# Start of a four-stage transformer block: ScalarE's table before its two weight loads, 20 fillers instead of 22, and new orders of work on five engines

**Profile.** One profiled execution on the slowest core, in us unless ns is written; L12 is line 12 of the kernel. 1 busy time (PEld: TensorE's weight loads), 2 busy tenths in 40 slices (PEclk: granted clock), 3 DMA queues, 4 the chain that ended last, 5 costly groups with the idle time before them and its releaser, 6 DMA issues.

```text
span 87.3 us, 1928 instructions; the slowest of 8 cores (86.5 to 87.3 us)
## 1 busy us (share of the span) xinstructions
PE 77.3 (88%) x676; PEld 52.3 (60%) x676; DVE 67.3 (77%) x219; ACT 44.5 (51%) x106; POOL 22.8 (26%) x60
## 2 busy tenths in 40 slices
PE   5999999999999696998999796999999999877850
PEld 3788899897878475754666332344444645664730
DVE  4465499999999896949999894988986475687840
ACT  2422889553521405583165950999688897004210
POOL 7242372624005306330445002001211060032000
PEclk9999999999999999999999999999999999999999
DMA  0933999960000000000003271000000000000011
GB/s 18 247 94 76 263 186 266 293 203 6 0 0 8 4 0 0 0 0 0 0 4 73 64 196 43 4 8 0 4 0 2 2 8 0 0 0 0 0 60 60
DMA packets 3409, 4.78 MB, mean 55 GB/s; under 512 B 264, under 2 KB 2888, under 8 KB 3144
## 3 DMA queue, kind: packets, MB, share of 16 engines
q1 hardware_dynamic: 3112, 4.14, 18.4%
q10 hardware_dynamic: 288, 0.53, 3.1%
HBM read 3.58 MB, written 0.26 MB: 44 GB/s over the span
## 4 chain that ended last, share of the span: by engine, by line
PE 49%; DVE 28%; SPq 5%; ACT 5%; issue 4%; DMA 3%; POOL 2%; DVEq 0%; POOLq 0%
DVE neg_max L1205 10%; PE gen L593 8%; PE p_o L943 7%; SPq L353 4%; DMA stack<-parts 3%; PE p_max L882 3%; PE p_score L920 2%; PE p_score L593 2%; PE gen L856 2%; DVE f_gh L1165 2%; PE p_o L856 2%; PE gen L683 2%; PE gen L920 1%; PE p_max L683 1%; PE p_max L593 1%
## 5 line engine op out<-in xcount | busy, mean ns | idle before, releaser
L1205 DVE TENSOR_REDUCE neg_max<-p_max 128x2 f32<-128x512 f32 x32 | 20.3, 685 | 2.8 <-PE p_max L882 2.6
L882 PE MATMUL p_max<-stack 64*128 64x256 bf16 x64 | 11.1, 274 | 2.4 <-DVE neg_max L1205 1.4
L577 ACT ACTIVATE prob<-p_score 128x512 f32<-128x512 f32 x22 | 12.3, 599 | 1.2 <-PE p_score L920 0.9
L412 POOL TENSOR_TENSOR ln_rstd<-ln_v,minus_half 128x2 f32<-128x2 f32 x8 | 5.7, 711 | 16.5 <-DVE ln_v L987 11.9
L882 PEld LDWEIGHTS p_max<-stack 64*128 64x128 bf16 x64 | 3.4, 94 | 9.2 <-DVE neg_max L1205 5.9
L943 PE MATMUL p_o<-prob,v_ones 128*32 128x256 f32 x128 | 8.4, 384 | 0.0
L593 PE MATMUL gen<-zeros 128*128 128x256 bf16 x43 | 6.9, 340 | 1.1 <-DVE zeros L961 1.1
L920 PE MATMUL p_score<-stack 64*128 64x256 bf16 x44 | 7.6, 272 | 0.0
L518 ACT ACTIVATE gated<-gated 128x256 f32<-128x256 f32 x14 | 5.9, 423 | 2.3 <-DVE gated L1073 1.6
L593 PEld LDWEIGHTS gen<-zeros 128*128 128x128 bf16 x43 | 5.2, 122 | 2.5 <-DVE zeros L961 1.1
L577 ACT ACTIVATE prob<-gen 128x512 f32<-128x512 f32 x10 | 6.0, 595 | 1.3 <-PE p_score L920 0.8
(11 more groups left out here) (225 smaller groups left out, 179.4 us busy)
## 6 DMA issues: line engine op xcount, KB each, us to landing
select<-in_select SPq DMA_DIRECT2D x1, 1536.0 KB, 12.8
late<-in_late SPq DMA_DIRECT2D x1, 1062.5 KB, 8.5
stack<-parts SPq DMA_DIRECT2D x6, 128.0 KB, 2.4
early<-in_early ACTq DMA_DIRECT2D x1, 257.5 KB, 3.5
x_in<-in_x SPq DMA_DIRECT2D x2, 128.0 KB, 4.8
values<-in_values ACTq DMA_DIRECT2D x1, 256.0 KB, 6.0
out<-x SPq DMA_DIRECT2D x2, 128.0 KB, 1.9
masks<-in_masks SPq DMA_DIRECT2D x1, 128.0 KB, 2.2
```

The lines of the kernel that those rows point to most:

```text
L412: pool.tensor_tensor(m["rstd"][:, :], m["v"][:, :], minus_half[:, :], ALU.pow).then_inc(s["rstd_done"].sem, 1)
L577: act.activation(prob[:, n % BATCH, :, :], p_score[head % 3][:, 0, :].rearrange("p (a t) -> p a t", a=2), ACT.Exp, scale=float(HD) ** -0.5 ...
L882: mm = pe.matmul(p_max[use % 2][:, 0, a * T:(a + 1) * T], q_stack[c][rows, p, a * P:(a + 1) * P], k_stack[c][rows, p, :], start=True, stop ...
L1205: dve.tensor_reduce(neg_max[:, at.c, :, half, n // 2], p_max[use % 2][:, 0, :].rearrange("p (a s) -> p a s", a=TILES), X, ALU.max, negate= ...
```

**Old kernel.**

| what | value |
|---|---|
| measured time, median of 2 runs | 90.69 us (90.47 to 90.91) |
| the profiled execution's own time | 89.12 us |
| its span on the slowest core (core 5) | 87.3 us (the others 86.5 and up) |
| granted clock of PE, all cores | 0.993 to 1.000 |
| PE busy | 77.3 us (88%) |
| DVE busy | 67.3 us (77%) |
| ACT busy | 44.5 us (51%) |
| chain that ended last, by engine | PE 49%, DVE 28%, SP queue 5%, ACT 5%, DMA 3% |
| DMA read | 3.58 MB, mean 55 GB/s |

**Reference program.**

```python
x = L0_attn_a_hidden_state                      # 16 x 256 x 128, f32
x = x + _L0_attn_a_ref(_layernorm(x), ...)      # gated linear attention (a scan over 256 steps)
x = x + _L0_ffn_ref(_layernorm(x), ...)         # base + routed low-rank experts, top 2 of 8
x = x + _L0_attn_b_ref(_layernorm(x), ...)      # softmax attention, 16 heads of 8, rope
x = x + _L0_ffn_ref(_layernorm(x), ...)         # the same ffn weights again

def _reference_tuple_inner(hidden_state, Wq, bq, Wk, bk, Wv, bv, Wg, bg, Wo, bo):
    q = hidden_state @ Wq + bq
    k = jax.nn.sigmoid(hidden_state @ Wk + bk)
    g = jax.nn.sigmoid(hidden_state @ Wg + bg)
    v = hidden_state @ Wv + bv
    # state = state * g[:, :, None] + k[:, :, None] * v[:, None, :];  o = q @ state
    out = outs @ Wo + bo
```

**Modification.** ACT now waits for the zeros, runs one Tanh on a column of them into an unused tile, which loads its table, and only then issues the loads of `early` and `values`. SP's loads of x stay first in its list. The fillers are placed anew: 20 instead of 22 at the start, and 1 instead of 21 ahead of the first turn. The lists of all engines are reordered; each holds the same steps as before.

```diff
@@ ORDER, sync
-x_load.0 x_load.1 place0.1 shift0.0 place1.1 place3.1 place4.1 place2.1 place5.1 shift1.0
+x_load.0 x_load.1 place0.1 place1.1 place3.1 shift0.0 place4.1 place2.1 place5.1 shift1.0
@@ ORDER, scalar
-ln1_norm.0 ln1_xT.0 vo_out.0 tg.0 ln1_norm.1 tk.0 q_out.0 ln1_xT.1 scale1.0 scale2.0 tk.1 scale4.0 tg.1 scale8.0
+ln1_norm.0 ln1_xT.0 ln1_norm.1 vo_out.0 tg.0 ln1_xT.1 q_out.0 tk.0 tg.1 scale1.0 scale2.0 scale4.0 tk.1 q_out.1
...
@@ ORDER, tensor
-ln1_T.0 vo.0 zg.0 zk.0 q.0 v.0 ln1_T.1 lev0.0 zk.1 lev1.0 zg.1 q.1 lev2.0 v.1 lev4.0 lev8.0 lev0.1 lev16.0 lev32.0
-lev64.0 lev1.1 lev128.0 y.0 lev2.1 lev4.1 ln2_T.0 f1_routed.0 lev8.1 lev16.1 lev32.1 lev64.1 lev128.1 y.1 f1_ghT.0
+ln1_T.0 vo.0 zg.0 ln1_T.1 q.0 zk.0 zg.1 zk.1 lev0.0 lev1.0 q.1 lev2.0 v.0 v.1 lev4.0 lev0.1 lev1.1 lev8.0 lev2.1
+lev16.0 lev32.0 lev64.0 lev128.0 y.0 lev4.1 lev8.1 lev16.1 lev32.1 ln2_T.0 lev64.1 f1_routed.0 lev128.1 y.1 f1_base.0
...
@@ ORDER, vector
-ln1_stats.0 ln1_norm.0 ln1_stats.1 g.0 ln1_norm.1 k.0 v_out.0 qm.0 scale1.0 diag.0 scale2.0 keep1.0 scale4.0 k.1
+ln1_stats.0 ln1_norm.0 ln1_stats.1 ln1_norm.1 g.0 qm.0 k.0 scale1.0 g.1 scale2.0 diag.0 scale4.0 keep1.0 k.1
...
@@ WARM
-    "start": (22, 0), "ln1_T": (21, 0), "zg": (2, 0), "lev2": (0, 3), "ln2_T": (10, 0), "f1_routed": (4, 6), "ln3_T":
-    (6, 0), "bq": (4, 0), "max1": (0, 1), "wo": (0, 8), "ln4_T": (0, 11), "f2_routed": (0, 4), "f2_ghT": (0, 3),
+    "start": (20, 0), "ln1_T": (1, 0), "lev1": (1, 0), "q": (0, 1), "lev128": (1, 0), "lev8": (0, 2), "lev16": (0, 5),
+    "lev64": (0, 1), "y": (0, 3), "f1_ghT": (4, 0), "f1_routed": (0, 5), "ln3_T": (11, 0), "max4": (1, 0), "max9": (2,
+    0), "score3": (1, 0), "max3": (0, 1), "wo": (0, 10), "ln4_T": (0, 9), "f2_routed": (0, 4), "f2_ghT": (0, 3),
@@ build
+        idle = sb("idle", [P, 1])
@@ block.scalar
+            act.wait_ge(zeros_ready.sem, 1)
+            act.activation(idle[:, :], zeros[:, 0:1], ACT.Tanh)
             act.dma_start(loaded["early"][:, :], dram["early"]).then_inc(early_loaded.sem, 16)
             act.dma_start(loaded["values"][:, :], dram["values"]).then_inc(values_loaded.sem, 16)
             act.wait_ge(early_loaded.sem, 16)
```

More of the change, by code:

```diff
@@ L62 @@
 ORDER = {
-    "sync": """x_load.0 x_load.1 place0.1 shift0.0 place1.1 place3.1 place4.1 place2.1 place5.1 shift1.0 shift2.0 shift0.1 shift1.1
+    "sync": """x_load.0 x_load.1 place0.1 place1.1 place3.1 shift0.0 place4.1 place2.1 place5.1 shift1.0 shift2.0 shift0.1 shift1.1
 shift2.1 store.0 store.1""",
-    "gpsimd": """row_order.1 ln1_rstd.0 ln1_rstd.1 tot1.0 tot2.0 tot4.0 tot8.0 tot16.0 tot32.0 tot1.1 tot2.1 tot4.1 tot8.1 tot16.1
-tot32.1 x1b.0 ln2_rstd.0 ln2_rstd.1 x1b.1 ln3_rstd.0 rot_q.0 rest_q.0 lo_q.0 ln3_rstd.1 rot_q.1 rest_q.1 shift0.0
@@ L67 @@
[L67 to L76, removed]
@@ L77 @@
-lev64.0 lev1.1 lev128.0 y.0 lev2.1 lev4.1 ln2_T.0 f1_routed.0 lev8.1 lev16.1 lev32.1 lev64.1 lev128.1 y.1 f1_ghT.0
[L78 to L85, removed]
-f2_out.1""",
-    "vector": """ln1_stats.0 ln1_norm.0 ln1_stats.1 g.0 ln1_norm.1 k.0 v_out.0 qm.0 scale1.0 diag.0 scale2.0 keep1.0 scale4.0 k.1
@@ L88 @@
[L88 to L92, removed]
+    "gpsimd": """ln1_rstd.0 ln1_rstd.1 tot1.0 tot2.0 tot1.1 tot2.1 tot4.0 tot8.0 tot16.0 tot32.0 tot4.1 tot8.1 tot16.1 x1b.0 tot32.1
@@ new lines @@
+ln2_rstd.0 x1b.1 ln2_rstd.1 row_order.1 ln3_rstd.0 rot_q.0 rest_q.0 lo_q.0 ln3_rstd.1 shift0.0 rot_q.1 rest_q.1 lo_q.1
+shift1.0 shift2.0 shift0.1 shift1.1 shift2.1 x3b.0 ln4_rstd.0 ln4_rstd.1 x3b.1""",
+    "scalar": """ln1_norm.0 ln1_xT.0 ln1_norm.1 vo_out.0 tg.0 ln1_xT.1 q_out.0 tk.0 tg.1 scale1.0 scale2.0 scale4.0 tk.1 q_out.1
+scale8.0 scale16.0 scale32.0 scale1.1 scale2.1 scale4.1 scale64.0 att.0 scale8.1 scale16.1 scale32.1 ln2_xT.0
+scale64.1 f1_exp.0 att.1 f1_ghT_out.0 ln2_xT.1 ln3_norm.0 f1_exp.1 ln3_xT.0 hi_q.0 f1_ghT_out.1 wo_rows.1 hi_k.0
@@ new lines @@
+mid_q.0 mid_k.0 stack0.0 ln3_norm.1 ln3_xT.1 stack1.0 stack2.0 hi_k.1 hi_q.1 mid_k.1 mid_q.1 shift0.0 stack3.0
+shift1.0 score0.0 score1.0 score2.0 score3.0 score4.0 score5.0 shift2.0 score6.0 score7.0 score8.0 score9.0 score10.0
+score11.0 shift0.1 score12.0 score13.0 score14.0 score15.0 score0.1 score1.1 score2.1 shift1.1 score3.1 score4.1
+score5.1 score6.1 score7.1 shift2.1 score8.1 score9.1 score10.1 score11.1 ln4_xT.0 score12.1 score13.1 score14.1
+score15.1 f2_exp.0 ln4_xT.1 f2_ghT_out.0 f2_exp.1 f2_ghT_out.1""",
+    "tensor": """ln1_T.0 vo.0 zg.0 ln1_T.1 q.0 zk.0 zg.1 zk.1 lev0.0 lev1.0 q.1 lev2.0 v.0 v.1 lev4.0 lev0.1 lev1.1 lev8.0 lev2.1
@@ new lines @@
+lev16.0 lev32.0 lev64.0 lev128.0 y.0 lev4.1 lev8.1 lev16.1 lev32.1 ln2_T.0 lev64.1 f1_routed.0 lev128.1 y.1 f1_base.0
+f1_ghT.0 f1_out.0 ln2_T.1 f1_routed.1 ln3_T.0 bq.0 bqs.0 f1_ghT.1 bk.0 bks.0 wo_rows.1 f1_base.1 f1_out.1 bv.0
+stack0.0 stack1.0 ln3_T.1 max0.0 max1.0 bk.1 bks.1 bqs.1 max2.0 max3.0 bq.1 stack2.0 max4.0 max5.0 stack3.0 max6.0
+max7.0 shift0.0 bv.1 max8.0 max9.0 max10.0 shift1.0 max11.0 score0.0 score1.0 max12.0 score2.0 max13.0 score3.0
+max14.0 max15.0 score4.0 max0.1 max1.1 score5.0 score6.0 score7.0 max2.1 shift2.0 max3.1 max4.1 av0.0 max5.1 max6.1
@@ new lines @@
+score8.0 score9.0 score10.0 max7.1 av1.0 max8.1 score11.0 score12.0 max9.1 shift0.1 score13.0 max10.1 max11.1
+score14.0 score15.0 av2.0 max12.1 score0.1 score1.1 score2.1 max13.1 av3.0 shift1.1 score3.1 score4.1 score5.1 max14.1
+max15.1 wo.0 score6.1 score7.1 av0.1 shift2.1 score8.1 score9.1 score10.1 ln4_T.0 score11.1 av1.1 score12.1 score13.1
+score14.1 f2_routed.0 score15.1 av2.1 av3.1 wo.1 ln4_T.1 f2_routed.1 f2_ghT.0 f2_base.0 f2_out.0 f2_base.1 f2_ghT.1
+f2_out.1""",
+    "vector": """ln1_stats.0 ln1_norm.0 ln1_stats.1 ln1_norm.1 g.0 qm.0 k.0 scale1.0 g.1 scale2.0 diag.0 scale4.0 keep1.0 k.1 scale8.0
@@ new lines @@
+qm.1 scale16.0 keep2.0 scale1.1 keep4.0 scale32.0 v_out.0 scale2.1 scale64.0 keep8.0 diag.1 scale4.1 att.0 keep1.1
+v_out.1 keep2.1 scale8.1 x1.0 scale16.1 ln2_stats.0 scale32.1 keep4.1 keep8.1 scale64.1 att.1 f1_max.0 f1_rank.0
+f1_weigh.0 f1_gh.0 x1.1 ln2_stats.1 x2.0 ln3_stats.0 f1_max.1 ln3_norm.0 f1_rank.1 f1_weigh.1 f1_gh.1 rope_q.0
+rope_k.0 rot_k.0 rest_k.0 x2.1 lo_k.0 ln3_stats.1 ln3_norm.1 bv_out.0 max0.0 max1.0 rope_k.1 max2.0 max3.0 rope_q.1
+rot_k.1 max4.0 rest_k.1 max5.0 lo_k.1 max6.0 max7.0 bv_out.1 max8.0 max9.0 max10.0 max11.0 max12.0 max13.0 max14.0
@@ L93 @@
 max15.0 max0.1 max1.1 max2.1 max3.1 max4.1 max5.1 max6.1 max7.1 max8.1 max9.1 norm0.0 max10.1 max11.1 max12.1 max13.1
-max14.1 max15.1 norm1.0 oT.0 x3.0 ln4_stats.0 norm0.1 f2_max.0 f2_rank.0 norm1.1 oT.1 x3.1 ln4_stats.1 f2_weigh.0
+norm1.0 oT.0 max14.1 max15.1 x3.0 ln4_stats.0 norm0.1 f2_max.0 f2_rank.0 norm1.1 oT.1 f2_weigh.0 x3.1 ln4_stats.1
 f2_gh.0 f2_max.1 f2_rank.1 f2_weigh.1 f2_gh.1 x4.0 x4.1""",
```

**Forecast.** The prediction took PE's own queue, with 43 fillers ahead of the first turn, to bound the kernel where the change acts. From 90.7 us it took 0.8 for the start and 0.5 for the new orders: 89.4 us, range 87.6 to 91.2.

**After the run.** The edit cost 3.5% of the run time.

The changed kernel takes 93.15 us (median of 11 runs, 92.11 to 94.02) against 89.84 us for the kernel before in the same comparison (10 runs). The ratio is 1.035, with a 95% interval of 1.029 to 1.041: slower by 3.3 us.

What follows compares the result with a forecast made beforehand.

Steps and rivals of the forecast that it cites:

- The start is bound by 43 fillers in TensorE's queue: First turn: x is written at 6.6 us but 43 fillers delay it to about 7.8; removing 22 makes it wait for data.
- The early weights leave ScalarE at 2.5 us: Load of early on ACT: zeros, table and a short Tanh move its issue from 0.73 to 2.5 us, landing at 6.0.
- the forecast 6.0 to 6.6 us: Predicted start of the first turn, 1.2 to 1.8 us earlier than before.
- The next step, vo: Step after the first turn: needs values, issued at about 3.0 us instead of 1.2, with landing taken as 7.4.
- the worst case: Values takes its full 6.0 us, lands at 9.0, and vo starts 0.8 us later than its 8.2 before.
- What the first turn gains is carried on, 0.8 us: Chain on PE until some 20 us: the earlier first turn leaves 0.8 us of gain after vo's wait for values.
- The sum: Whole kernel: 90.7 - 0.8 - 0.5 = 89.4 us.
- The new orders give 0.5 us: Reordered lists: 0.5 us gained, above all because SP's queue no longer holds two placements behind shift0.0 in the 1.96 us stretch.
- the other side: Slow side at the start: values takes 6.0 us beside masks and late, PE stands at vo until 9.0, total 91.5 us.

**Why the prediction was wrong.**

**The main cause.** The new orders of the attention half, from about 39 us on, make the loss, by a late small transfer together with a late value product, and by a fall of TensorE's clock behind them. With only these orders new the kernel took 92.30 us, 1.035 of the time before (1.032 to 1.039); with only the new start and the orders up to there new, the ratio was 1.005. In the attention half the 4 KB transfer of the first shift is turned later and issued later, behind three placements of 128 KB on SyncE's queue instead of one. TensorE works in order, and the first score waits for it: from the first split of maxima to that score it is 7.0 to 7.6 us instead of 4.5. In this thin stretch (TensorE busy 1.02 of 2 us on the slowest core) begins the second part of the cost: the granted clock falls from 1.0 to 0.50, which is 1.2 GHz instead of 2.4, and stays there for about 7 us on every core of the changed kernel (7 or 10 us with the attention orders alone). With 14 fillers put only into the idle places of this stretch, the clock stayed at 0.99 or more and the ratio fell from 1.035 to 1.016. So at least about 1.9 of the 3.5 points are the clock; the other 1.6 hold the rest of the new order and what the fillers themselves cost.

With the transfer put forward and the first value product (av0.0) set where the kernel before has it, the two cores of one execution whose clock stayed up took 51.4 us from the first stacking of q and k to the end, as in the kernel before (51.0 to 51.9), and the six whose clock fell 52.6 to 52.8. So these two moves and the clock together account for the loss of the attention half, by these cores; how much each of the two moves gives back was not separated. The Trainium skill, in "TensorE: Matmul & The Clock Gate", Part 1, says that "the default state is throttled, and activity releases the throttle"; the runs agree, since added matmuls on zeros alone kept the clock up.

**Step by step.**

- *The start is bound by 43 fillers in TensorE's queue, and with 22 gone the turn waits for data.* Right. The first turn's first weights went in at 5.3 to 6.4 us on the eight cores; on the slowest core before its first matmul had come at 7.8.
- *The early weights leave ScalarE at 2.5 us, since the table load and a Tanh come first.* Wrong, with no harm: the table load began at 0.74 us and the transfer was issued at 1.04, while the table was still loading. In this trace an issue in ScalarE's list did not wait for the table load and the activation ahead of it to end. So the first turn came even sooner than the forecast 6.0 to 6.6 us on most cores.
- *The next step, vo, waits for its weights (the transfer of values) until about 7.4 us.* Right in size: it started at 6.8 to 7.5 us on the eight cores, and the landing at 9.0 us of the worst case did not happen.
- *What the first turn gains is carried on, 0.8 us.* This step failed too. The forecast looked at the first turn and at vo, and not at what the new list put behind them. The second stream's turn was moved from behind v.0 to ahead of q.0 and zk.0, and its x is there at 7.0 us in both kernels; on the slowest core TensorE stood for 1.18 us until 9.20 us, and q.0 and zk.0, whose input was ready, waited behind it. On the four cores whose clock stayed up in the start, the first stacking of q and k began at 34.5 to 35.6 us against 34.9 to 36.2 before, on the four others at 36.3 to 37.3. The new front with the old attention half gave 1.005 (1.001 to 1.010), no gain, and the median of its ten executions lay 1.9% above that of the kernel before.
- *The clock.* The sum took TensorE's clock as given. It had been 0.99 to 1.0, and the diff takes 22 of 43 matmuls out of the first 8 us and leaves idle time. On four of eight cores the clock was down to 0.50 for a part of the time between 9 and 13 us, and four projection matmuls took 1.9 us there instead of 1.03. It made these four cores the late ones, and the slowest core is one of them. Even so the kernel is hardly faster without it: with fillers in both waits of the start the clock stayed at 1.00 there, and the ratio was 1.033 against 1.035, within the intervals. Why the delay of the start and the loss of the attention half do not add up is not shown.
- *The new orders give 0.5 us, above all because two placements go ahead of the first shift on SyncE's queue.* This step failed, and with the wrong sign; it is the one that decided. What it counted is real: the stretch of 1.96 us is the long issue of one placement, five of the eight cores before had one (1.76 to 2.07 us), TensorE waited 0.55 to 0.80 us for a placement on them, and from the first stacking of q and k to the end they took 51.6 to 51.9 us against 51.0 on the other three. In the changed kernel this wait is gone. The step put at nothing what the small transfer that now goes behind two more placements holds up, and it feeds the first score. From its issue to its use it is now 2.8 to 3.4 us instead of 2.4, its issue came 0.4 us later after its rows were written, and its turn on TensorE, which now has stack3.0 ahead of it as well as max6.0 and max7.0, another 1.7 us later. With the clock that fell behind it, the way from the first stacking to the end took 53.2 to 54.1 us. The Trainium skill, "DMA: Bandwidth & Descriptors", section "Queues, rings and completion order", says that descriptors of one queue are consumed in ring order on each DMA engine; the trace agrees as far as it shows this, with 2.98 us from issue to landing behind three placements.
- *The range and the other side.* 91.5 us was given as the strongest way to the slow side, by a late transfer of values, and it already lay outside the range of 87.6 to 91.2 us. The slow side came by another road, at 93.15 us. The sum also started from 90.7 us, the median of two runs, where the kernel before took 89.84 in the comparison.

**What did not work as a single cure.** Putting the first shift forward alone left the ratio at 1.034: on six cores the wait moved to the second shift transfer in front of score4.0, on the two others to a placement, and the clock fell on all. Moving av0.0 alone made it 1.057. Three things hang together here, the small transfer, the work that fills its wait, and the clock that this work keeps up.

**What to carry to other kernels.**

When a diff reorders in-order engines, take each wait for a transfer in the new list and ask what now stands behind it and what stands in front to fill it: a small transfer that feeds the next stage goes ahead of the large ones on its queue. Where the list leaves TensorE thin, look at the granted clock behind it as well: here the fall cost about as much again as everything else in the new order (1.9 and 1.6 points). Fillers that test or hold the clock belong in idle time only, ahead of a wait and not ahead of a matmul that someone awaits, or they cost what they save: 27 fillers, many of them ahead of awaited matmuls, held the clock at 0.99 or more and left the ratio at 1.039, and 14 in idle time brought it to 1.016.

**What the runs showed that was not expected.**

- In the changed kernel and in the one with only the attention orders new, no single idle time of TensorE ahead of the second fall was longer than 1.3 us. On core 1 of the latter it was busy for 0.88 and 1.52 us in the two stretches of 2 us ahead of the one in which the clock fell.
- Whether the clock falls is not fixed by the program. In one execution two cores kept 0.997 and 0.999 and six fell to 0.973 to 0.979, and from the first stacking to the end they differed by 1.2 to 1.4 us. The kernel with the new front and the old attention half shows it too: core 4 had the clock at 0.50 from 56 us on after a stretch with 1.10 of 2 us busy, core 0 kept 1.00 after one with 1.18:

```profile
52.00:54.00 2.00, 1.10 (x16) 0.29 (x9) 0.60 (x2) 0.00 (x0) 0.57 (x3) 1.00 0.34 94
...
58.00:60.00 2.00, 2.00 (x21) 0.59 (x16) 1.04 (x2) 1.57 (x3) 0.57 (x3) 0.50 0.00 0
```

```profile
52.00:54.00 2.00, 1.18 (x14) 0.32 (x5) 0.68 (x2) 0.00 (x0) 0.57 (x3) 1.00 0.28 78
...
58.00:60.00 2.00, 2.00 (x30) 0.90 (x23) 1.39 (x3) 1.83 (x5) 0.57 (x3) 1.00 0.00 0
```

- In the kernel before (core 5) TensorE was busy throughout from 2 to 8 us, with 11 matmuls from 2 to 4 us and 20 from 6 to 8 us, nearly all fillers, and the granted clock reads 1.00 in both stretches. The first fillers ran at about half the rate of the later ones, so in the first microseconds of a trace the rate of the matmuls is to be read beside the clock's row.
